# A mixture-of-experts layer behind cross- and causal attention: experts over sorted blocks of 128 tokens in place of all experts for all tokens

## What was changed

The router's two picks of each token are counted with products of ones (`post_rank`), which gives each pick a row in a sorted table in memory (`xs`), a region for each expert. GpSimd writes each token's normalized row twice, by an indirect transfer, into that table (`scatter`). A table in SBUF says for each block of 128 rows which expert and which rows it has; the engines read it into registers (`value_load`). Batches 0 to 2 form one group of 31 blocks and batch 3 another of 15, which is the number needed in the worst case of routing; blocks beyond the real ones go to spare rows. For each block SyncE loads 128 rows, TensorE transposes them and computes gate and up with tokens as the stationary side and the expert's 448 columns streamed, and the result is transposed and multiplied by `W2T` in f32 (no split). The result goes back to the same rows of the table, is gathered by token on GpSimd and added with its routing weight on VectorE (`combine`). The table is filled once at the start from the identity tile, so that unused rows hold finite numbers. The scales of w1 are laid out once as rows over all partitions, and those of w3 are folded into `W2T`. The routing transposes and the spread routing weights are gone. The core of the diff (the lines taken away are those of the kernel above):

```diff
+GROUPS = ((0, 1, 2), (3,))
+CAP = tuple(len(g) * S for g in GROUPS)
+NBLK = tuple((2 * len(g) * S + E_ * (P - 1)) // P for g in GROUPS)
+NB = sum(NBLK)
+SPARE = E_ - 1
+FK = -(-FFN // P)
+XBUF, YBUF, GBUF = 4, 4, 8
...
+            def post_rank(b):
+                pe.wait_ge(pick_s, b + 1)
                 if b < B - 1:
...
+                    misc_free(slot_s, b + 1)
+                else:
+                    pe.wait_ge(lsub_s, B)
+                bk, at = post_bank(b), PICK_AT[b]
+                for back in range(1, NT + 1 + (NT * b if b < B - 1 else 0)):
+                    pe.matmul(bk[:, 0:(NT + 1) * E_], ONES16[:, :], PICK[:, at - back:at - back + NT + 1, :],
+                              start=(back == 1), stop=False)
+                pe.matmul(bk[:, 0:NT * E_], BEFORE[:, :], PICK[:, at:at + NT, :], start=False, stop=True)\
+                  .then_inc(rank_s, 1)
...
+            sp.wait_ge(raw_s[1], 16)
+            for g in range(2):
+                n = E_ * CAP[g] // P + SPARE
+                sp.dma_start(xs[g].rearrange("(n p) d -> p n d", p=P), ident.unsqueeze(1).to_broadcast([P, n, D]))\
+                  .then_inc(fill_s, 16)
...
+            def load_block(i):
+                g = group_of(i)
+                if i in (0, NBLK[0]):
+                    sp.wait_ge(scat_s[g], 16 * 2 * NT * len(GROUPS[g]))
+                    sp.wait_ge(tab_s, g + 1)
+                if i >= XBUF:
+                    sp.wait_ge(bT_s, i - XBUF + 1)
+                rows[i] = sp.value_load(RTAB[0:1, i:i + 1], min_val=0,
+                                        max_val=E_ * CAP[g] + (SPARE - 1) * P)
+                sp.dma_start(XB[:, i % XBUF, :], xs[g][bass.ds(rows[i], P), :]).then_inc(xin_s[i % XBUF], 16)
+            def store_block(i):
+                sp.wait_ge(y_s, i + 1)
+                sp.dma_start(xs[group_of(i)][bass.ds(rows.pop(i), P), :], YB[:, i % YBUF, :])\
+                  .then_inc(yst_s[i % YBUF], 16)
+            def store_out(b):
+                sp.wait_ge(comb_s2, NT * (b + 1))
+                sp.dma_start(out[b].rearrange("(t p) d -> p t d", p=P),
+                             X[:, b * NT:(b + 1) * NT, :]).then_inc(out_s, 16)
+            sp.wait_ge(exp_s, 3 * G)
+            for i in range(XBUF):
+                load_block(i)
+            for i in range(NB):
+                store_block(i)
+                if i + XBUF < NB:
+                    load_block(i + XBUF)
+            for b in range(B):
+                store_out(b)
...
+            expert = {}
+            def load_expert(i):
+                if i in (0, NBLK[0]):
+                    pe.wait_ge(tab_s, group_of(i) + 1)
+                expert[i] = pe.value_load(ETAB[0:1, i:i + 1], min_val=0, max_val=E_ - 1)
+            def block_T(i):
+                pe.wait_ge(xin_s[i % XBUF], 16 * (i // XBUF + 1))
+                if i:
+                    pe.wait_ge(blo_s, i)
+                pe.transpose(BT_BANK[:, 0:P], XB[:, i % XBUF, :], ident).then_inc(bT_s, 1)
+            def gate_up(i):
+                f = bass.ds(expert[i] * FFN, FFN)
+                pe.wait_ge(blo_s, i + 1)
+                if i >= 2:
+                    pe.wait_ge(gs_s, i - 1)
+                pe.matmul(g_bank(i)[:, 0:FFN], xTh[:, i % 2, :], w1_flat[:, f], start=True, stop=False)
+                pe.matmul(g_bank(i)[:, 0:FFN], xTl[:, i % 2, :], w1_flat[:, f], start=False, stop=True)\
+                  .then_inc(gate_s, 1)
+                if i >= 2:
+                    pe.wait_ge(up_s, i - 1)
+                pe.matmul(u_bank(i)[:, 0:FFN], xTh[:, i % 2, :], w3_flat[:, f], start=True, stop=False)
+                pe.matmul(u_bank(i)[:, 0:FFN], xTl[:, i % 2, :], w3_flat[:, f], start=False, stop=True)\
+                  .then_inc(gu_s, 1)
+            def up_T(i):
+                pe.wait_ge(up_s, i + 1)
+                if i:
+                    pe.wait_ge(upT_s, i)
+                for c in range(FK):
+                    w = min(P, FFN - c * P)
+                    ins = pe.transpose(UT_BANK[0:w, c * P:(c + 1) * P], up[:, i % 2, c * P:c * P + w], ident)
+                ins.then_inc(ut_s, 1)
+            def down(i):
+                pe.wait_ge(upT_s, i + 1)
+                if i:
+                    pe.wait_ge(y_s, i)
+                e = expert.pop(i)
+                for c in range(FK):
+                    w = min(P, FFN - c * P)
+                    ins = pe.matmul(Y_BANK[:, 0:D], upT[0:w, i % 2, c * P:(c + 1) * P], W2T[0:w, bass.ds(e, 1), c, :],
+                                    start=(c == 0), stop=(c == FK - 1))
+                ins.then_inc(dn_s, 1)
+            w1_flat = W1T[:, :, :].rearrange("p j c -> p (j c)")
+            w3_flat = W3T[:, :, :].rearrange("p j c -> p (j c)")
+            pe.wait_ge(w2T_s, E_)
+            pe.wait_ge(slot_s, len(GROUPS[0]))
+            load_expert(0)
+            block_T(0)
+            for i in range(NB + 2):
+                if i + 1 < NB:
+                    block_T(i + 1)
+                if i < NB:
+                    gate_up(i)
+                if i >= 2:
+                    down(i - 2)
+                if i + 1 < NB:
+                    load_expert(i + 1)
+                if 1 <= i <= NB:
+                    up_T(i - 1)
+                if i in POST_H_IT:
+                    post_H(B - 1, POST_H_IT.index(i))
+                {T4_IT: post_T4, LOGITS_IT: post_logits, RANK_IT: post_rank}.get(i, lambda b_: None)(B - 1)
...
+            def block_lo(i):
+                dve.wait_ge(bhi_s, i + 1)
+                dve.scalar_tensor_tensor(xTl[:, i % 2, :], BT_BANK[:, 0:P], cs("g2"), xTh[:, i % 2, :].bitcast(F32),
+                                         ALU.mult, ALU.subtract).then_inc(blo_s, 1)
+            def scale_gate(i):
+                dve.wait_ge(gate_s, i + 1)
+                dve.tensor_tensor(gs[:, i % 2, :], g_bank(i)[:, 0:FFN],
+                                  S1B[:, bass.ds(expert.pop(i), 1), :], ALU.mult).then_inc(gs_s, 1)
+            def make_up(i):
+                dve.wait_ge(sil_s, i + 1)
+                dve.wait_ge(gu_s, i + 1)
+                if i >= 2:
+                    dve.wait_ge(ut_s, i - 1)
+                dve.tensor_tensor(up[:, i % 2, :], u_bank(i)[:, 0:FFN], gs[:, i % 2, :], ALU.mult).then_inc(up_s, 1)
+            def combine(n):
+                b, t = divmod(n, NT)
                 dve.wait_ge(hx_s, b + 1)
+                for k in range(2):
+                    m = 2 * n + k
+                    if k:
+                        own.wait()
+                    dve.wait_ge(yg_s[m % GBUF], 16 * (m // GBUF + 1))
+                    ins = dve.scalar_tensor_tensor(X[:, n, :], YG[:, m % GBUF, :], WTOK[:, b, t, k:k + 1], X[:, n, :],
+                                                   ALU.mult, ALU.add)
+                    if k:
+                        ins.then_inc(comb_s2, 1)
+                    else:
+                        own.step(ins)
+            dve.wait_ge(s1_loaded, 16)
+            load_expert(0)
+            block_lo(0)
+            for i in range(NB):
+                if i + 1 < NB:
+                    block_lo(i + 1)
+                scale_gate(i)
+                if i + 1 < NB:
+                    load_expert(i + 1)
+                make_up(i)
+                if i in POST_H_IT:
+                    post_H(B - 1, POST_H_IT.index(i))
+                if i == POST_H_IT[1]:
                     mean_square(B - 1)
+                if i == LOGITS_IT:
                     post_logits(B - 1)
+                if i == ROUTE_IT:
                     route(B - 1)
+                if i == SLOT_IT:
+                    slots(B - 1)
+                if 0 <= i - COMBINE_IT < NT * len(GROUPS[0]):
+                    combine(i - COMBINE_IT)
+            for n in range(max(0, NB - COMBINE_IT), B * NT):
+                combine(n)
...
+            def block_hi(i):
+                act.wait_ge(bT_s, i + 1)
+                if i >= 2:
+                    act.wait_ge(gu_s, i - 1)
+                act.activation(xTh[:, i % 2, :], BT_BANK[:, 0:P], ACT.Copy, scale=cs("g2")).then_inc(bhi_s, 1)
+            def silu(i):
+                act.wait_ge(gs_s, i + 1)
+                act.activation(gs[:, i % 2, :], gs[:, i % 2, :], ACT.Silu).then_inc(sil_s, 1)
+            def read_upT(i):
+                act.wait_ge(ut_s, i + 1)
+                if i >= 2:
+                    act.wait_ge(dn_s, i - 1)
+                act.activation(upT[:, i % 2, :], UT_BANK[:, :], ACT.Copy).then_inc(upT_s, 1)
+            def read_y(i):
+                act.wait_ge(dn_s, i + 1)
+                if i >= YBUF:
+                    act.wait_ge(yst_s[i % YBUF], 16 * (i // YBUF))
+                act.activation(YB[:, i % YBUF, :], Y_BANK[:, 0:D], ACT.Copy).then_inc(y_s, 1)
+            block_hi(0)
+            for i in range(NB + 2):
+                if i + 1 < NB:
+                    block_hi(i + 1)
+                if i < NB:
+                    silu(i)
+                if i >= 2:
```

(191 more changed lines are left out.)

284 lines of the change are left out of this document (102 added, 182 removed).

## The program it belongs to

```python
hn = rms(h, g2).reshape(T, D)                       # T = 2048, D = 128
probs = softmax(hn @ w_gate.T)                      # E = 8
tv, ti = jax.lax.top_k(probs, 2)
tv = tv / tv.sum(-1, keepdims=True)
rw = zeros((T, E)).at[arange(T)[:, None], ti].set(tv)
for e in range(E):                                  # FFN = 448
    up = silu(hn @ qgroup(w1[e]).T) * (hn @ qgroup(w3[e]).T)
    moe = moe + rw[:, e:e+1] * (up @ qgroup(w2[e]).T)
out = x + tanh(g_ffn) * (h + moe)
```

## Baseline

| | us |
|---|---|
| median of 3 runs | 677.03 (676.0 to 680.21) |
| span of the profiled execution | 677.5 |
| TensorE busy, matrix products | 571.1 (84%) |
| VectorE busy | 523.0 (77%) |
| GpSimd busy | 410.6 (61%) |
| ScalarE busy | 406.6 (60%) |
| share of TensorE, expert stage (470 to 677) | 194.9 of 207 |

### Profiler output for the unedited kernel

How to read it: one execution, slowest core, us unless ns; L and a number is a source line. 1 busy time by engine, 2 the same in 40 slices (tenths; PEclk the granted TensorE clock), 3 DMA queues, 4 the chain that set the end, 5 groups by cost and what they waited for, 6 DMA issues and landing times.

```text
span 677.5 us, 10625 instructions
## 1 busy us (share of the span) xinstructions
PE 571.1 (84%) x3150; PEld 447.0 (66%) x3150; DVE 523.0 (77%) x1344; ACT 406.6 (60%) x902; POOL 410.6 (61%) x591
## 2 busy tenths in 40 slices
PE   3686799545988998889898899888889999999996
PEld 2556749433765786668676686676667777777774
DVE  7989985989798979798889988862466566666564
ACT  2553573234676756665768656664467677677673
POOL 2206815544469746875488658524467777777775
PEclk9886899866999998999989899969799999999999
DMA  8100202000000000000000000030000300300300
GB/s 326 63 0 2 109 1 110 0 0 1 0 2 1 1 2 1 0 2 1 2 1 0 1 1 2 1 126 1 1 2 1 139 2 0 139 0 0 139 0 15
DMA packets 6065, 20.32 MB, mean 30 GB/s; under 512 B 353, under 2 KB 4706, under 8 KB 4738
## 3 DMA queue, kind: packets, MB, share of 16 engines
q1 hardware_dynamic: 6018, 19.75, 7.9%
HBM read 18.64 MB, written 1.11 MB: 29 GB/s over the span
## 4 chain that ended last, share of the span: by engine, by line
DVE 28%; PE 26%; POOL 22%; ACT 12%; issue 9%; DMA 1%; SPq 0%; POOLq 0%; ACTq 0%; DVEq 0%
POOL up_lo L1751 17%; PE bank L596 4%; PE bank L648 4%; ACT probsT_hi L1456 4%; ACT probs L1442 3%; DVE neg_max L1067 3%; PE bank L532 2%; PE bank L666 2%; PE bank L434 2%; DVE bn_parts L830 1%; PE bank L761 1%; PE bank L683 1%; PE bank L762 1%; DVE q_sin L1059 1%; DVE probsT_lo L1085 1%
## 5 line engine op out<-in xcount | busy, mean ns | idle before, releaser
L1751 POOL TENSOR_TENSOR up_lo<-up,up_hi 128x512 fp32r<-128x512 f32 x112 | 148.1, 1325 | 65.5 <-ACT up_hi L1540 65.4
L1271 DVE SCALAR_TENSOR_TENSOR up<-bank,q_scale,silu 128x512 f32<-128x512 f32 x112 | 83.7, 749 | 74.0 <-POOL up_lo L1751 60.4
L1533 ACT ACTIVATE silu<-bank,q_scale 128x512 f32<-128x512 f32 x112 | 76.9, 688 | 61.7 <-PE bank L762 61.6
L1698 POOL TENSOR_SCALAR probs<-probs,inv_sum 128x512 f32<-128x512 f32 (+3 forms) x128 | 65.7, 531 | 67.7 <-DVE inv_sum L1075 67.7
L648 PE MATMUL bank<-kT,q_rope 128*128 128x256 f32 (+3 forms) x256 | 97.1, 476 | 11.3 <-ACT probs L1442 9.6
L1442 ACT ACTIVATE probs<-bank,neg_max 128x256 f32<-128x256 f32 (+3 forms) x128 | 67.1, 534 | 42.5 <-DVE neg_max L1067 42.4
L1085 DVE SCALAR_TENSOR_TENSOR probsT_lo<-bank,kv_scale,probsT_hi 128x512 fp32r<-128x512 f32 (+3 forms) x128 | 65.6, 542 | 23.3 <-ACT probsT_hi L1456 23.3
L1540 ACT ACTIVATE up_hi<-up 128x512 fp32r<-128x512 f32 x112 | 69.9, 624 | 8.5 <-DVE up L1271 8.5
L1456 ACT ACTIVATE probsT_hi<-bank,kv_scale 128x512 fp32r<-128x512 f32 (+3 forms) x128 | 64.6, 535 | 13.3 <-PE bank L666 13.0
L648 PEld LDWEIGHTS bank<-kT,q_rope 128*128 128x128 f32 x256 | 40.8, 197 | 29.1 <-ACT probs L1442 14.5
L1067 DVE TENSOR_REDUCE neg_max<-bank 128x1 f32<-128x256 f32 (+3 forms) x128 | 56.2, 480 | 1.6 <-PE bank L651 1.5
(11 more groups left out here) (229 smaller groups left out, 1490.3 us busy)
## 6 DMA issues: line engine op xcount, KB each, us to landing
rw_bcast<-routing SPq DMA_DIRECT2D x4, 2048.0 KB, 7.1
raw_odd<-in_raw SPq DMA_DIRECT2D x2, 1792.0 KB, 10.6
raw_even<-in_raw SPq DMA_DIRECT2D x1, 1792.0 KB, 7.3
raw_even<-in_raw SPq DMA_DIRECT2D x1, 1280.0 KB, 10.4
pack<-in_pack SPq DMA_DIRECT2D x1, 1152.0 KB
x_res<-in_x SPq DMA_DIRECT2D x4, 256.0 KB, 3.7
rope<-in_rope SPq DMA_DIRECT2D x1, 1024.0 KB, 14.8
out<-x_res SPq DMA_DIRECT2D x4, 256.0 KB, 2.8
```

The source lines that it names most:

```text
L1271: dve.scalar_tensor_tensor(up[:, j % 2, :], bank[2 * gu_slot(j) + 1][:, :], qscl[:, Q_W3 + j:Q_W3 + j + 1], sil[:, j % 2, :], ALU.mult, AL ...
L1533: act.activation(sil[:, j % 2, :], bank[2 * gu_slot(j)][:, :], ACT.Silu, scale=qscl[:, Q_W1 + j:Q_W1 + j + 1]).then_inc(silu_s, 1)
L1698: ins = pool.tensor_scalar(e, e, rinv[:, g % 4, qt:qt + 1], 1.0, ALU.mult, ALU.mult)
L1751: pool.tensor_tensor(up_lo[:, j % 4, :], up[:, j % 2, :], up_hi[:, j % 4, :].bitcast(F32), ALU.subtract).then_inc(uplo_s, 1)
```

## Timing with the edit

Slower: a run takes 23.5% more time than it did.

The changed kernel takes 837.67 us (837.4 to 839.95, 4 runs), against 677.66 us (4 runs) for the kernel before; the ratio is 1.235, with a 95% interval of 1.231 to 1.239. It is 160 us slower. The profiled execution has a span of 835.6 us, against 677.5.

The account below looks back on a forecast made before the run. The prediction took a store-to-load round trip through memory to bound the block stage: 480 us to the first block, 290 for 46 blocks at 6.3 and 20 for the tail make 790 us, range 735 to 865.

Parts of the forecast that it names:

- The step that the forecast rested on: Block loop: a round trip through memory (store, next load, transpose), not TensorE's 3.9 us a block, sets the pace.
- The time of the loop: Block stage: one round trip of 5.6 to 6.4 us, taken as 6.3; 46 blocks make 290 us.
- TensorE's part of the ring: Block loop, TensorE's share of the round trip: transpose 0.3, gate and up 1.4, down 1.1 us.
- the lower clock: TensorE idling between bursts is granted less clock, 0.85 between 100 and 200 us before the change.
- Issue and semaphores: Block loop, SyncE between read-out of y and the next load: about 0.5 us, an estimate.
- The landing: Block loop, a block's load arriving after its issue: 2.0 to 2.8 us.
- TensorE's own work: Per block: gate and up 1.4, five transposes 1.4, down 1.1 us; 3.9 us, 180 us for 46 blocks.
- each gate and up product: TensorE in a block: four products over 448 columns, about 0.35 us each by the 512-column rows.
- The start: First block waits for the third batch's scatter, with indirect transfers on GpSimd inside attention; blocks start near 480 us.
- An indirect transfer: GpSimd's in-order queue inside attention, eight a batch: 1 us each, taken between nothing and 2.0.
- The tail: After the blocks: last store, gathers and final store, about 20 us.
- The other side: Block stage: loads stay ahead, TensorE's 3.9 us sets pace, 660 us; chances faster 0.05, within 1% 0.03.

## Afterwards

### Why the prediction was right, and which of its terms were off

**The main cause.** The experts' work per block was cheaper than before, but each block's rows were asked for only after the result of an earlier block had been read out, and TensorE stood at the head of its next step until they came. With SyncE's load put ahead of its store, and nothing else changed, the kernel took 679.8 us in place of 837.7: 158 of the 160 us that the change had cost. With six load buffers in place of four (and six gather buffers in place of eight), and the store still ahead of the load, it took 665.0 us, so it was the distance between issue and use, not the order in the queue.

**The step that the forecast rested on held.** It said that the round trip store, load, transpose would set the pace, not TensorE's sum. The trace shows that ring: y is read out, the store goes out, then the load, and the transpose that waits for it starts when it lands, with 2.7 us of TensorE idle in a period of 6.9.

**The time of the loop was taken too short by a tenth.** Forecast: 6.3 us a block, 290 us in all; measured: 6.9 us and 319 us from the first transpose to the last y. TensorE's part of the ring (transpose, gate and up, down) was put at 2.8 us; in the step read from the trace it took 3.7 (599.54 to 603.22), at the lower clock level. Issue and semaphores were put at 0.5 us from the end of y's read-out to the load's issue; it was 1.13 us (603.50 to 604.63), of which 0.76 lie between the end of the store's issue and the load's, where SyncE's program has a wait and reads the row number into a register. The landing was 1.8 us, below the 2.0 to 2.8 that were taken. So two terms were too small by 1.5 us together and one too large by some 0.9 (the 6.3 us left 2.7 for it, room for a lower clock included): that the sum missed by only a tenth is in part luck.

**TensorE's own work was mis-sized, and the clock hid it.** The forecast added 0.35 us for each gate and up product because a 512-column one lasts 0.395. Products overlap: in the kernels whose loads are not late, four of them start 0.20 us apart while each lasts 0.37, and with six load buffers a whole block takes 2.71 us where no other work comes between, not 3.9. In the changed kernel the same work took 4.2 us (6.9 less 2.7), because the products between two waits ran at the lower clock. The two errors cancelled: 3.9 was about right for the wrong reason. The forecast spoke of the lower clock but gave it little room: with the load put ahead of the store, the same products in the block stage took 147.5 us of busy time at a granted clock of 0.95, against 213.7 at 0.69. These 66 us come beside 91 us of idle time that went.

**The start was underrated.** Forecast: blocks from 480 us; measured: 499.6. An indirect transfer was taken as 1 us; it holds GpSimd 0.96 us with 0.30 us between two and one longer gap of 1.9 in eight, so a batch costs 11 to 12 us, not 8. With these transfers of batches 0 to 2 taken off GpSimd (plain transfers from SyncE to fixed rows, so the routed placement is left out) the kernel took 806.6 us, 31 less, and the blocks started at 471.2. With the load put ahead of the store as well it took 646.5 us: the two costs lie one behind the other. Together they exceed the 160 us lost, because without the wait the blocks take less than the old expert stage (with six load buffers 164 us from the first block to the end, against 222). A further 16 us of delay at the last attention head was not in the forecast; its cause is open, since moving the rank products and the scatters behind them by one head saved nothing (838.6 us).

**The tail was right.** From the last y at 818.7 us to the end it is 17 us, where 20 were forecast.

**The other side was a real one.** The forecast put its strongest counter-case, loads that stay ahead, at 660 us. With six load buffers, when the loads do stay ahead, the kernel takes 665.0 us, 2% less than the 678.2 of the kernel before measured beside it. That the two numbers lie so close is luck: the forecast had 460 us to the first block, 180 for the blocks and 20 for the tail, and that run has 500, 147 and 17. The idea of the change was worth something; a load that SyncE issues only behind the store of the fourth block back ate it, together with the scatters on GpSimd.

### What to carry to other kernels

When a loop loads through memory, mark for each load the instruction behind which it is issued, and count the steps from there to its use; buffers give a distance only if nothing later in the loop stands ahead of the load in the issuing engine's program. A stall of TensorE can cost well over its length, since the work between two stalls may run at the lower clock (here 91 us of idle time came with 66 us of longer products). Price TensorE by the distance between the starts of its products, not by the duration of one.

### What the runs showed of the hardware that was not expected

- With a stall of 2.7 us in 6.9 the granted clock was 0.69 over the 320 us of the block stage; without it the same products ran at 0.95 to 0.96, and the starts of 448-column products lay 0.20 us apart in place of 0.37.
- An indirect transfer of 128 rows occupies GpSimd for 0.96 us and lands 2.2 us (scatter) or 2.5 us (gather) after its issue. By the Trainium skill's page "DMA: Bandwidth & Descriptors", section "Anatomy of one DMA — SWDGE (gpsimd) path", a transfer takes about 2.0 us and its bytes over 436 GB/s, which for 64 KB is an estimate of 2.15 us; the scatter agrees, the gather is a little longer. The plain loads from SyncE, which that fit is not for, landed after 1.8 us.
- Between the issue of a store and the issue of the next load, with one number read into a register, SyncE's queue showed 1.11 to 1.13 us from start to start in the steps of three kernels (loads behind the fourth, the fifth and the sixth block back).
- An f32 product of the down step shows as two in the trace: 368 for 46 blocks of four.
